# Input statistics moved from VectorE to ScalarE, and three softmax steps cut by bank of 512 columns

### Which function is being tuned?

```python
x = x + tanh(g_xattn) * xattn(layernorm(x), ctx_4096)     # windowed attention, window 16, 8 heads
x = x + tanh(g_ffn)   * ffn(layernorm(x))                 # four mixed streams, 50 Sinkhorn iterations

def xattn(x, cond):                                       # x: (32, 64, 512)
    q = pointwise(Wq, x); k = pointwise(Wk, cond); v = pointwise(Wv, cond)
    dots = einsum('bhdt,bhdtw->bhtw', q, k_windows) * scale
    return pointwise(Wo, einsum('bhtw,bhdtw->bhdt', softmax(dots), v_windows))
```

### What was edited?

VectorE's `bn_stats` and `bn_aggr` of the input are dropped. ScalarE makes two passes over the input instead, each with an accumulated sum: the mean (scaled), then the mean of the squared deviations; both write their elementwise output into `xn`, which the normalisation overwrites later. The shift, the exponential and the transposition of a softmax group become two instructions of 512 columns each, with a semaphore count by bank. The reduction to the maximum stays one instruction.

```diff
                 def softmax_shift(n):
...
-                        v.wait_ge(tr, n.n - 1)
+                        v.wait_ge(tr, n.banks_done(-BANKS))
                     settle(v)
-                    v.tensor_tensor(prob[n.b][:], s_ps[n.g][:], negmax[n.b][:].unsqueeze(2)
-                                    .broadcast_to([P, BANKS * GT * V, KW]), ALU.add).then_inc(sub, 1)
+                    for j in range(BANKS):
+                        v.tensor_tensor(prob[n.b][:, of_bank(j)], s_ps[n.g][:, of_bank(j)],
+                                        negmax[n.b][:, of_bank(j)].unsqueeze(2).broadcast_to([P, GT * V, KW]),
+                                        ALU.add).then_inc(sub, 1)
...
                 def turn(n):
-                    v.wait_ge(ex, n.n + 1)
                     if n.at(-2).exists():
                         v.wait_ge(pv, n.n - 1)
-                    settle(v)
-                    v.transpose(prob_t[n.b][:].rearrange("p j e h u t -> p (j e h u t)"),
-                                prob[n.b][:].rearrange("p a k -> p (a k)")).then_inc(tr, 1)
+                    for j in range(BANKS):
+                        v.wait_ge(ex, n.banks_done(j + 1))
+                        settle(v)
+                        v.transpose(prob_t[n.b][:, j].rearrange("p e h u t -> p (e h u t)"),
+                                    prob[n.b][:, of_bank(j)].rearrange("p a k -> p (a k)")).then_inc(tr, 1)
...
-                    if s3.exists():
-                        v.wait_ge(x_ld[s3.b], s3.uses * 16)
-                        if s.at(2).exists():
-                            v.wait_ge(st1, s3.p)
-                        settle(v)
-                        v.bn_stats(stats1[:], x_in[s3.b][:]).then_inc(st1_raw, 1)
-                        v.wait_ge(st1_raw, s3.p + 1)
-                        if s1.exists():
-                            v.wait_ge(xn_rdy, s1.p + 1)
-                        settle(v)
-                        v.bn_aggr(mv1[s3.b][:], stats1[:]).then_inc(st1, 1)
...
                 def exponentials(n):
-                    a.wait_ge(sub, n.n + 1)
-                    settle(a)
-                    a.activation(prob[n.b][:], prob[n.b][:], ACT.Exp, scale=SCALE).then_inc(ex, 1)
+                    for j in range(BANKS):
+                        a.wait_ge(sub, n.banks_done(j + 1))
+                        settle(a)
+                        part = prob[n.b][:, of_bank(j)]
+                        a.activation(part, part, ACT.Exp, scale=SCALE).then_inc(ex, 1)
...
+                def input_statistics(s3):
+                    a.wait_ge(x_ld[s3.b], s3.uses * 16)
+                    if s3.at(-2).exists():
+                        a.wait_ge(q_mm, s3.p - 1)
+                        a.wait_ge(xn_rdy, s3.p - 1)
+                    settle(a)
+                    a.activation(xn[s3.b][:], x_in[s3.b][:], ACT.Identity, scale=-T ** -1.5,
+                                 accum_out=mv1[s3.b][:, 0:1]).then_inc(st1_raw, 1)
+                    a.wait_ge(st1_raw, s3.p + 1)
+                    settle(a)
+                    a.activation(xn[s3.b][:], x_in[s3.b][:], ACT.Square, scale=T ** -0.5, bias=mv1[s3.b][:, 0:1],
+                                 accum_out=mv1[s3.b][:, 1:2]).then_inc(st1, 1)
+                    a.wait_ge(st1, s3.p + 1)
+                    settle(a)
...
                     if s3.exists():
-                        a.wait_ge(st1, s3.p + 1)
-                        if s1.exists():
-                            a.wait_ge(xn_rdy, s1.p + 1)
-                        settle(a)
+                        input_statistics(s3)
                         inverse_deviation(s3, st1, mv1, ln1, ln1_a, y1)
```

More of the change, by code:

```diff
@@ L128, in n, with banks_done @@
         return self.step.i * (2 * NG) + (self.step.c * NG + self.g)
+    def banks_done(self, k):
+        return self.step.i * (2 * NG * BANKS) + ((self.step.c * NG + self.g) * BANKS + k)
     @property
@@ L171, in build @@
         v_bd = [sb(f"v_bd{b}", [P, BANKS, QD, NBLK, V, HW]) for b in range(2)]
-        stats1 = sb("stats1", [P, 6])
         mv1 = [sb(f"mv1_{b}", [P, 2]) for b in range(2)]
@@ L265, in run_pairs, with of_bank @@
                     program(Step(i, c))
+        def of_bank(j):
+            return slice(j * GT * V, (j + 1) * GT * V)
         def row(t, s):
@@ L329, in tiles, with refine_and_apply @@
             return t.rearrange("p (t n) -> p t n", t=QT)
-        def refine_and_apply(eng, s, mv, ln, step, src, dst, done, ready=lambda eng: None):
+        def refine_and_apply(eng, s, mv, ln, step, src, dst, done, ready=lambda eng: None, to_negmean=-1.0):
             var, y, t, negmean = mv[:, 1:2], ln[:, 1:2], ln[:, 2:3], ln[:, 0:1]
@@ L336, in refine_and_apply @@
             ready(eng)
-            eng.tensor_scalar(negmean, mv[:, 0:1], -1.0, None, ALU.mult).then_inc(step, 1)
+            eng.tensor_scalar(negmean, mv[:, 0:1], to_negmean, None, ALU.mult).then_inc(step, 1)
             eng.wait_ge(step, s.p * 4 + 1)
@@ L367, in normalise_input @@
                 eng.wait_ge(q_mm, s2.p - 1)
-            refine_and_apply(eng, s2, mv1[s2.b], ln1[s2.b], nw1, x_in[s2.b][:], xn[s2.b][:], xn_rdy, settle)
+            refine_and_apply(eng, s2, mv1[s2.b], ln1[s2.b], nw1, x_in[s2.b][:], xn[s2.b][:], xn_rdy, settle, T ** 0.5)
         with nc.Block() as block:
@@ L466, in scores @@
                     if n.n >= NG:
-                        pe.wait_ge(sub, n.n - (NG - 1))
+                        pe.wait_ge(sub, n.at(1 - NG).banks_done(0))
                     for j in range(BANKS):
@@ L485, in values @@
                         pe.wait_ge(vx[s.b], s.uses * 16 * 3 * QD)
-                    pe.wait_ge(tr, n.n + 1)
+                    pe.wait_ge(tr, n.banks_done(BANKS))
                     if n.at(-1).exists():
@@ L576, in _ @@
                     pair(Step(p // 2, p % 2))
-                pe.wait_ge(sub, GROUPS)
+                pe.wait_ge(sub, GROUPS * BANKS)
                 pe.wait_ge(l_ev, PAIRS)
@@ L741, in pair @@
                         softmax_shift(second)
-                    if s3.exists():
-                        v.wait_ge(x_ld[s3.b], s3.uses * 16)
-                        if s.at(2).exists():
-                            v.wait_ge(st1, s3.p)
-                        settle(v)
-                        v.bn_stats(stats1[:], x_in[s3.b][:]).then_inc(st1_raw, 1)
-                        v.wait_ge(st1_raw, s3.p + 1)
-                        if s1.exists():
-                            v.wait_ge(xn_rdy, s1.p + 1)
-                        settle(v)
-                        v.bn_aggr(mv1[s3.b][:], stats1[:]).then_inc(st1, 1)
-                        if s3.fixed and s3.p == 0:
-                            normalise_input(v, s3)
+                    if s3.fixed and s3.p == 0:
+                        normalise_input(v, s3)
                     if second.exists():
@@ L1137, in pair @@
                     if s3.exists() and not (s3.fixed and s3.p == 0):
+                        if s3.fixed and s3.p == 1:
+                            pool.wait_ge(xn_rdy, 1)
                         normalise_input(pool, s3)
```

### What does the profiler show before the change?

The page is one execution under the profiler, slowest core; times in us unless marked ns, Lnnn a source line. Parts: engine busy times, 40 slices in busy tenths (PEclk is TensorE's granted clock), DMA queues, the critical chain, the costliest instruction groups (busy, mean ns, idle before and its releaser), DMA issues.

```text
span 396.5 us, 14571 instructions
## 1 busy us (share of the span) xinstructions
PE 260.1 (66%) x5216; PEld 188.2 (47%) x5216; DVE 326.3 (82%) x903; ACT 221.4 (56%) x922; POOL 197.9 (50%) x318
## 2 busy tenths in 40 slices
PE   3467788889888988898887651707455554402794
PEld 0234455455545654655555431606344454302694
DVE  6378898888988888889788547997888988999595
ACT  4355556654575457555663312776787777877200
POOL 8546487667776787678755310005444444000162
PEclk9999999999999999999999865555788886555999
DMA  5254425553544345544433018700000000000058
GB/s 194 52 141 128 132 63 154 143 152 68 146 149 142 93 131 144 144 108 117 120 100 94 28 54 224 201 2 0 0 1 2 1 0 0 1 0 2 0 164 261
DMA packets 27866, 36.20 MB, mean 91 GB/s; under 512 B 4768, under 2 KB 13216, under 8 KB 27808
## 3 DMA queue, kind: packets, MB, share of 16 engines
q1 hardware_dynamic: 27808, 35.39, 31.7%
HBM read 17.65 MB, written 8.39 MB: 66 GB/s over the span
## 4 chain that ended last, share of the span: by engine, by line
DVE 37%; issue 19%; POOL 17%; ACT 14%; PE 9%; POOLq 1%; DVEq 1%; DMA 1%; ACTq 0%
DVE m L850 9%; POOL q_bd L359 7%; DVE negmax L678 6%; DVE o_ps L844 5%; PE s_ps L619 4%; POOL z_all L1101 3%; DVE b_ps L844 3%; DVE prob L683 2%; DVE stats L722 2%; POOL x_res L1135 2%; ACT v_sb L971 2%; ACT prob L924 2%; DVE o_ps L841 2%; ACT z_all L1074 2%; PE b_ps L563 2%
## 5 line engine op out<-in xcount | busy, mean ns | idle before, releaser
L601 PE MATMUL a_ps<-gbd,xr_all 128*128 128x128 f32 x128 | 26.3, 371 | 47.2 <-ACT xn L1070 17.7
L700 DVE STREAM_TRANSPOSE prob_t<-prob 128x1024 f32<-128x1024 f32 x32 | 39.9, 1246 | 17.8 <-ACT prob L924 17.8
L924 ACT ACTIVATE prob<-prob 128x1024 f32<-128x1024 f32 x32 | 33.9, 1059 | 31.5 <-DVE prob L683 31.5
L359 POOL TENSOR_SCALAR q_bd<-z_all,small_sb,consts_sb 128x512 f32<-128x512 f32 x62 | 47.4, 782 | 7.1 <-ACT z_all L984 7.1
L1101 POOL TENSOR_TENSOR z_all<-o_all,rden 128x512 f32<-128x512 f32 x32 | 34.0, 1064 | 25.7 <-ACT rden L937 25.6
L601 PEld LDWEIGHTS a_ps<-gbd,xr_all 128*128 128x128 f32 x128 | 22.8, 268 | 50.3 <-POOL gbd L1143 45.0
L683 DVE TENSOR_TENSOR prob<-s_ps,negmax 128x1024 f32<-128x1024 f32 x32 | 39.2, 1225 | 5.8 <-DVE negmax L678 5.5
L850 DVE TENSOR_TENSOR m<-m,o_ps 128x80 f32<-128x80 f32 x196 | 37.1, 230 | 8.0 <-ACT o_ps L1053 7.4
L678 DVE TENSOR_REDUCE negmax<-s_ps 128x32 f32<-128x1024 f32 x32 | 38.4, 1199 | 2.9 <-PE s_ps L476 2.9
L494 PE MATMUL o_ps<-v_bd,prob_t 128*32 128x68 f32 x2048 | 37.5, 224 | 4.7 <-issue 2.4
L476 PEld LDWEIGHTS s_ps<-k_bd,q_bd 64*64 64x64 f32 x2048 | 33.5, 137 | 14.0 <-issue 14.0
(11 more groups left out here) (141 smaller groups left out, 697.1 us busy)
## 6 DMA issues: line engine op xcount, KB each, us to landing
v_bd<-v_t SPq DMA_DIRECT2D x64, 72.2 KB, 2.2
x_in<-x SPq DMA_DIRECT2D x16, 256.0 KB, 3.1
ctx_in<-ctx SPq DMA_DIRECT2D x16, 256.0 KB, 3.4
x_res<-x SPq DMA_DIRECT2D x16, 256.0 KB, 3.8
xn_scratch<-xn SPq DMA_DIRECT2D x16, 256.0 KB, 3.0
out<-z_all SPq DMA_DIRECT2D x16, 256.0 KB, 2.8
v_bd<-v_t SPq DMA_DIRECT2D x64, 36.1 KB, 2.3
v_bd<-v_t SPq DMA_DIRECT2D x64, 34.0 KB, 2.0
```

The source lines that it names most:

```text
L359: ins = eng.tensor_scalar(q_bd[s.b][:, :, k, :], q_sb[s.b].rearrange("p (a t) -> p a t", t=TB), small_sb[:, C_BQ:C_BQ + 1], side_mask[:, k ...
L601: mm = pe.matmul(a_ps[:, c], row(xr_all, s)[:, c], gbd[s.b][:, t].rearrange("p a i -> p (a i)"), start=True, stop=True)
L700: v.transpose(prob_t[n.b][:].rearrange("p j e h u t -> p (j e h u t)"), prob[n.b][:].rearrange("p a k -> p (a k)")).then_inc(tr, 1)
L924: a.activation(prob[n.b][:], prob[n.b][:], ACT.Exp, scale=SCALE).then_inc(ex, 1)
```

### How long did it take before?

| what | value |
|---|---|
| time, median of 3 runs | 398.61 us (398.37 to 398.73) |
| profiled execution: its own time, its span | 398.27 us, 396.5 us |
| busy over the span: PE, DVE, ACT, POOL | 260.1, 326.3, 221.4, 197.9 us |
| 120.48 to 133.47 us: PE, DVE, ACT, POOL busy | 11.04, 11.36, 7.46, 9.31 us |
| the same stretch: granted TensorE clock, as a share of full speed | 1.00 |
| 240 to 396 us: PE, DVE, ACT, POOL busy | 72.41, 134.50, 96.49, 42.61 us |

### Did it help?

Change in run time: -1.7%.

The changed kernel takes 391.81 us (median of 4 runs, 391.28 to 392.12) against 398.63 us for the kernel before (398.37 to 398.73): a ratio of 0.9828, with a 95% interval from 0.9811 to 0.9845. It is faster by 6.8 us.

The account below looks back on a forecast made before the run. A closed chain through GpSimd's untouched 7 us was taken as the bound, with VectorE nearly full; about 0.35 us a pair over some 15 pairs gains 5 us, about 0.7 us is lost at the start: 394.3 us, range 390.8 to 398.6.

Parts of the forecast that it names:

- a closed chain: Attention stage, one pair of batch rows: addition through VectorE, ScalarE and GpSimd's 7 us to x_res sets the 12.99 us period.
- The gain on the chain: First group's exponential ends near 124.6 instead of 125.00; GpSimd's 1.16 us wait shrinks about 0.35 us, 5 us over some 15 pairs.
- The work taken off VectorE: Attention pairs: VectorE loses 0.86 us of input statistics; about 1 us a pair only if VectorE were the bound.
- The halved instructions: VectorE in each attention pair: instructions cut in halves give back some 0.4 us of the saving.
- nearly full: VectorE in the attention stage has almost no idle time, but does not set the 12.99 us period alone.
- The new passes on ScalarE: After the second exponential: about 1.7 us with their wait, finishing as GpSimd ends x_res; GpSimd's idle 1.17 us absorbs delay first.
- The term that failed: At the kernel's start, two ScalarE passes replace a shorter pair of instructions once, a loss of about 0.7 us.

### Why was the prediction right in its direction and its chain, and wrong in one term?

The main cause of the 6.8 us is the cut by bank of the first softmax group in each turn. Put whole again, that group alone took the gain away (398.50 us, where the kernel before took 398.93 us beside it), while the second group put whole kept it (393.38 us).

The bound. The prediction said that a closed chain sets the turn of the attention pipeline (one pair of batch entries): VectorE's addition, maximum, shift and output statistics, ScalarE's deviation behind the exponential and a copy, GpSimd's unbroken 7 us up to the prepared residual x_res, and the next addition. That held. GpSimd's stretch is 6.98 us before and 6.94 us after, and the way from the addition to it fell from 5.87 to 5.53 us, about what the turn fell.

The gain on the chain. The prediction took 0.35 us a turn from the second half exponential ending some 0.4 us earlier, over some 15 pairs, 5 us. The second half ended 0.34 us earlier, counted from the addition, and the thirteen full turns fell from 168.09 to 163.23 us, 0.37 us each, 4.86 us in all. The price of a half came from a copy of 512 columns at 0.67 us; a half exponential took 0.63 us, a whole one 1.06 us. The Trainium skill, "ScalarE: Activation LUTs", What ACT_TABLE_LOAD costs, has 186 ns plus 0.833 ns a column for an activation with immediate scale and bias; by an estimate from it the two would take 0.61 and 1.04 us, and the trace agrees within 0.02 us.

The work taken off VectorE. The prediction counted it as worth nothing while the closed chain stands. That held too: with the statistics moved and nothing cut, the kernel took 399.66 us, and VectorE's wait for the second exponential grew from 0.39 to 1.33 us. With the cut alone it took 393.07 us. The move isn't shown to have brought time in the turns (12.61 us with the cut alone, 12.56 us with both, one trace each); it made VectorE wait longer. The halved instructions were to give back some 0.4 us a pair on VectorE; they gave back 0.26 us (a shift 1.22 to 1.29 us, a transposition 1.25 to 1.31 us, two of each).

What the prediction left out there: it called VectorE "nearly full" and did not say where VectorE's own program would stop the turn. That second bound lies at about 12.85 us. Putting the output's deviation ahead of the copy of the values, in the kernel before and with nothing cut, shortened the chain on ScalarE by 0.53 us (from the exponential's start to the deviation's, 1.53 us before and 1.00 us then), and the turn stopped at 12.85 us (397.99 us in all, against 399.08 us beside it) with VectorE waiting no longer for GpSimd. The closed chain's gain could come through because the cut shortens VectorE's program too, and the first group's cut is enough for that: with the second group put whole the turn stayed at 12.54 us, although VectorE's second transposition still started 2.55 us after its shift began (2.58 us before). There the first group's transposition starts 2.33 us after its shift began, where it had been 2.58 us. The prediction did expect VectorE's program to become about 1 us shorter, but it gave no reason why the cut should move both bounds far enough; that it did was partly luck.

The new passes on ScalarE. The prediction gave them 1.7 us and expected them done as GpSimd ends x_res, with a delay to be taken up by idle time. They took 1.66 us from the start of the first to the end of the second accumulator read, and ended 0.12 us before x_res. The input's deviation came 0.5 to 0.6 us after x_res had ended, GpSimd waited 0.75 to 0.81 us for it, and its idle time ahead of the division shrank from 1.17 to 0.35 us. The delay was taken up, as forecast.

The term that failed is the start: "the two passes replace a shorter pair of instructions once, about 0.7 us" of loss. Instead the first addition came 1.81 us earlier (41.03 us, where it had been 42.84 us). That term is 2.5 us off, as much as the forecast of 394.3 us lies above the measured 391.8 us; what else differed, such as the 0.48 us more after the last addition, about cancels.

Three things had been missed. The first input's longer statistics cost nothing, because VectorE's normalisation behind them ended at 8.85 us in both kernels, beside a long GpSimd instruction (below). The second input's deviation began even earlier, at 10.47 us instead of 10.93 us, since its statistics no longer stand on VectorE behind the preparation of constants. And while the pipeline fills, VectorE has nothing to do between the shift and the transposition of a first group, so that the chain runs straight through shift, exponential and transposition: the wait for the first exponential fell from 1.32 to 0.30 us. Not every cut was a gain there: in the group after it that wait rose from 0.37 to 1.49 us, in part in place of the statistics, and the transposition started 2.78 us after its shift, where it had been 2.55 us.

With the statistics moved alone the first addition came at 42.62 us, with the cut alone at 40.81 us; with only the transpositions whole again it came at 42.16 us. So the earlier start is the cut's: in the cut kernel the head start of the second input is lost again before the first addition.

### What carries over to other kernels?

Follow the chain once around the turn before pricing a change: work taken from a busy engine that waits for another at the end of its turn becomes a wait, and cutting the one operation that stands ahead of the long unbroken stretch moves the turn. Look for the second bound as well, by the gap at which the busiest engine follows its own instructions; here it was 0.1 us from the first. And price the filling of a pipeline by its own chain, which is not that of the turns.

### What did the runs show of the hardware that had not been expected?

An accumulating activation of ScalarE shows as two instructions in the trace: the pass itself and a read of the accumulator of 0.19 us, with some 0.1 us from its end to the start of what waits for it. Of the two passes here the first takes 0.63 us and the second, whose bias comes from a tile, 0.72 us.

A VectorE instruction took over three times as long beside a GpSimd instruction on which it does not depend. GpSimd clears two tiles from 0.73 to 8.57 us. VectorE's normalisation in the changed kernel, at the start and at the end of the attention stage, where GpSimd has nothing in work:

```profile
6.93 1.92 DVE L352 TENSOR_SCALAR xn<-x_in,ln 128x512 f32<-128x512 f32 x1 [0.15 <-DVE ln L349]
...
229.68 0.55 DVE L352 TENSOR_SCALAR xn<-x,ln 128x512 f32<-128x512 f32 x1
```

```profile
0.73 7.84 POOL L1105 MEMSET v_bd<- 128x4624 f32 x2 [0.29 <-POOLq L1244]
```

The same operation takes 1.92 us beside the clearing and 0.55 us without it; in the kernel before it began earlier, at 6.39 us, took 2.46 us and ended at the same 8.85 us. In all eight traces it began between 6.39 and 7.19 us and ended at 8.85 us, 0.28 us after the clearing. The Trainium skill, "SBUF — State Buffer", Summary: rules for kernel authors, says that when VectorE is in its two-port mode, of a VectorE and a GpSimd instruction the second one to issue blocks fully until the first is done. The common end agrees with that. That the mode was in force here was not tried by a run, and no run left the clearing out.
